# Attention with a quantised FFN inside: group 3's queries, GpSimd's x integers and bias, the turns of step 9 and two PSUM banks are placed otherwise

### What is the reference?

```python
xn = layernorm(x)
kv_c, q_c = xn @ W_kv_down, xn @ W_q_down           # 64 and 192 wide
k = [kv_c @ W_k_nope, rope(kv_c @ W_k_rope)]        # 4 groups, 128 + 64 wide
q = [q_c @ W_q_nope, rope(q_c @ W_q_rope)]          # 16 heads
attn = softmax(causal(q k^T / sqrt(192))) @ (kv_c @ W_v)
h = gelu((round(xn / sx) @ round(w1 / sw1).T) * sx * sw1 + b1)   # sx = max|xn| / 127
ffn = (round(h / sh) @ round(w2 / sw2).T) * sh * sw2 + b2        # sh = max|h| / 127
out = x + attn @ W_o + ffn
```

### What was edited?

The queries of group 3 move from the end of turn 9 to turn 11, inside the FFN, and the four products of W_v and W_o (wvo) move two turns later each. The turns of step 9 come ahead of the filling for step 10 on TensorE. GpSimd makes the x integers and adds the bias before rotation 5 (group 3's tiles 3 to 7), and the integers of w2 after it. The transposes of w2's first half go from turn 27 to turn 26, where the warm products fall from 8 to 3. The spread of the x maximum uses bank 5 in place of 7, and ScalarE copies query (2, 1) ahead of query (2, 0).

```diff
-WARM_TURNS = {3: 8, 10 + 16: 8}
+WARM_TURNS = {3: 8, 10 + 16: 3}
...
-    9: [("b", "query", (3, 0)), ("b", "query", (3, 1))],
-    11: [("a", "wvo", 0)],
-    13: [("a", "wvo", 1)],
-    15: [("a", "wvo", 2)],
-    17: [("a", "wvo", 3)],
+    11: [("a", "query", (3, 0)), ("a", "query", (3, 1))],
+    13: [("a", "wvo", 0)],
+    15: [("a", "wvo", 1)],
+    17: [("a", "wvo", 2)],
+    19: [("a", "wvo", 3)],
     20: [("a", "out", (0, 0))],
     22: [("a", "out", (0, 1))],
-    27: [("a", "w", 2), ("b", "dg", 0)],
+    26: [("a", "w", 2)],
+    27: [("b", "dg", 0)],
...
-    if kind == "kb" or (kind, k) == ("x", 0) or (i % 2 == 0 and (FFN0 <= n < FFN_END or n == NSTEP)):
+    if kind == "kb" or (kind, k) in (("x", 0), ("xmax", 0)) or (i % 2 == 0 and (FFN0 <= n < FFN_END or n == NSTEP)):
         return 5
...
-            for i in (3, 4, 5):
-                rotate(i)
+            rotate(3)
+            rotate(4)
             pool.wait_ge(S["own_rounded"], 2)
             for k in range(2):
                 pool.tensor_scalar(qx_t[:, k, 0:T], xt[:, k, :], -MAGIC, 1.0, ALU.add, ALU.mult).then_inc(S["own_ints"], 1)
                 pool.wait_ge(S["own_ints"], k + 1)
-            weight_integers(1, w2_sb, w2q, D // P, "w2q_done")
             pool.wait_ge(S["b2_in"], 32)
             pool.wait_ge(S["own_in"], 16)
             pool.tensor_tensor(acc[:, :, :], acc[:, :, :], b2_row[:, :, :], ALU.add).then_inc(S["bias_done"], 1)
             pool.wait_ge(S["bias_done"], 1)
+            rotate(5)
+            weight_integers(1, w2_sb, w2q, D // P, "w2q_done")
             rotate(6)
...
-                    for kind, k, i in jobs(n, "a"):
+                    for kind, k, i in sorted(jobs(n, "a"), key=lambda job: job[:2] == ("query", (2, 0))):
                         job(kind, k, i)
...
-                if n + 1 < NSTEP:
+                if n + 1 < NSTEP and n != FFN0 - 1:
                     fill(n + 1)
                 for kind, k, i in jobs(n, "a"):
                     job(kind, k, i)
...
                 for k in range(len(halves(STEPS[n][2])) if is_att(n) else 0):
                     turn_probabilities(n, k)
+                if n == FFN0 - 1:
+                    fill(n + 1)
```

### What did one profiled run look like?

How to read it: one execution, slowest core, us unless ns; L and a number is a source line. 1 busy time by engine, 2 the same in 40 slices (tenths; PEclk the granted TensorE clock), 3 DMA queues, 4 the chain that set the end, 5 groups by cost and what they waited for, 6 DMA issues and landing times.

```text
span 161.2 us, 2833 instructions; the slowest of 8 cores (160.9 to 161.4 us)
## 1 busy us (share of the span) xinstructions
PE 147.0 (91%) x1042; PEld 96.6 (60%) x1046; DVE 100.5 (62%) x195; ACT 87.0 (54%) x158; POOL 62.2 (39%) x70
## 2 busy tenths in 40 slices
PE   4999999978999779899869999898999999999983
PEld 3777466456656636586646544563675758666762
DVE  0666469998479777268436478878775475373311
ACT  3024231428596830969675499968576553275410
POOL 3220140299868927799002999930000500000000
PEclk9999999999999999999999999999999999999999
DMA  5889638994498070000000000000000000000000
GB/s 130 224 193 270 212 61 164 360 364 95 159 297 134 4 260 0 4 0 4 0 0 4 0 0 0 0 0 4 0 0 2 0 4 0 0 6 0 0 33 33
DMA packets 7181, 12.17 MB, mean 76 GB/s; under 512 B 3712, under 2 KB 4736, under 8 KB 6912
## 3 DMA queue, kind: packets, MB, share of 16 engines
q1 hardware_dynamic: 7168, 12.00, 27.0%
HBM read 11.21 MB, written 0.26 MB: 71 GB/s over the span
## 4 chain that ended last, share of the span: by engine, by line
PE 73%; DVE 13%; ACT 6%; issue 5%; POOL 1%; POOLq 0%; DVEq 0%
PE psum L922 62%; PE psum L1126 8%; DVE small L791 3%; ACT p_sb L617 2%; ACT gelu_win L629 2%; PE psum L1006 1%; DVE q L856 1%; DVE q_swap L854 1%; DVE q_swap L855 1%; ACT x_sb L552 1%; PE psum L933 1%; DVE small L705 1%; DVE bnst L678 1%; DVE small L725 1%; ACT xt L541 1%
## 5 line engine op out<-in xcount | busy, mean ns | idle before, releaser
L922 PE MATMUL psum<-keys,q 128*128 128x512 f32 (+3 forms) x96 | 37.7, 508 | 1.4 <-DVE q L865 0.9
L791 DVE TENSOR_REDUCE small<-psum 128x1 f32<-128x512 f32 (+7 forms) x32 | 22.9, 751 | 16.5 <-PE psum L922 16.3
L617 ACT ACTIVATE p_sb<-psum,small 128x512 f32<-128x512 f32 (+7 forms) x32 | 23.5, 741 | 6.7 <-DVE small L791 6.7
L800 DVE TENSOR_REDUCE small<-gelu_win 128x1 f32<-128x1024 f32 x16 | 19.0, 1216 | 8.9 <-ACT gelu_win L629 8.9
L354 ACT ACTIVATE pt<-psum 128x512 f32<-128x512 f32 x24 | 13.9, 596 | 17.7 <-PE psum L1126 17.7
L922 PEld LDWEIGHTS psum<-keys,q 128*128 128x128 f32 x96 | 14.9, 191 | 11.5 <-issue 9.0
L1126 PE MATMUL psum<-identf,p_sb 128*128 128x128 f32 x144 | 19.7, 277 | 1.9 <-ACT p_sb L617 1.2
L629 ACT ACTIVATE gelu_win<-psum,small 128x1024 f32<-128x1024 f32 x16 | 18.6, 1202 | 4.9 <-PE psum L922 4.4
L1126 PEld LDWEIGHTS psum<-identf,p_sb 128*128 128x128 f32 x144 | 15.8, 141 | 5.8 <-issue 4.5
L922 PE MATMUL psum<-pt,kv_tok 128*64 128x128 f32 x288 | 17.8, 275 | 0.0
L922 PEld LDWEIGHTS psum<-pt,kv_tok 128*64 128x64 f32 x288 | 15.6, 137 | 1.5 <-issue 1.5
(11 more groups left out here) (111 smaller groups left out, 223.2 us busy)
## 6 DMA issues: line engine op xcount, KB each, us to landing
w_raw<-in_w SPq DMA_DIRECT2D x2, 1024.0 KB, 9.5
wo_sb<-in_w_o SPq DMA_DIRECT2D x1, 2048.0 KB, 10.2
x_sb<-in_x SPq DMA_DIRECT2D x3, 512.0 KB, 8.8
wqn<-in_wqn_t SPq DMA_DIRECT2D x4, 384.0 KB, 7.9
tab<-in_tab_k SPq DMA_DIRECT2D x2, 512.0 KB, 6.9
wq<-in_wqr SPq DMA_DIRECT2D x4, 192.0 KB, 6.5
x_sb<-in_x SPq DMA_DIRECT2D x2, 256.0 KB, 3.3
keys<-keys SPq DMA_DIRECT2D x2, 256.0 KB, 11.0
```

What stands on the lines that cost most here:

```text
L617: ins = act.activation(p_sb[m % 2][:, c0:c0 + w], s[:, c0:c0 + w], ACT.Exp, bias=sm["mcol"][:, nb:nb + 1], accum_out=sums_of(n)[:, at:at + 1])
L791: ins = dve.tensor_reduce(sm["mcol"][:, nb:nb + 1], slot[n % 2][:, c0:c0 + w], AX.X, ALU.max, negate=True)
L800: dve.tensor_reduce(sm["hmax"][:, f:f + 1], gelu_window(c), AX.XY, ALU.max, apply_absolute_value=True)\
L922: return pe.matmul(dst, lhs, rhs, start=start, stop=stop, skip_group_check=True)
```

### How fast was the old version?

| | |
|---|---|
| time, median of 3 runs | 165.03 us (164.76 to 165.42) |
| the profiled execution's own time | 163.99 us |
| its span on the slowest core | 161.2 us (cores 160.9 to 161.4) |
| TensorE matmuls busy | 147.0 us (91%) |
| VectorE busy | 100.5 us (62%) |
| ScalarE busy | 87.0 us (54%) |
| GpSimd busy | 62.2 us (39%) |
| chain that ended last | TensorE 73%, VectorE 13%, ScalarE 6%, issue 5% |

### What did the forecast say?

TensorE was taken to bound the kernel where the change acts. The terms 2.1 + 0.5 + 0.8 + 0.5 summed to 3.9 us, taken as 3.5, giving 161.5 us, range 160.6 to 163.3.

### What happened to the run time?

Change in run time: -2.6%.

The kernel after takes 160.61 us (median of 4 executions, 160.46 to 160.67) against 164.89 us for the kernel before in the same session (median of 4). The ratio is 0.9737, 95% interval 0.9707 to 0.9767: 4.3 us faster (3.8 to 4.8), where 3.5 was forecast.

A forecast was written before the change was run, and what follows sets the result against it.

The forecast's parts named there:

- the direction: Whole kernel: faster with chance 0.90, same 0.07, slower 0.03.
- TensorE's gaps as what counts: After 86.3: TensorE bounds, busy 23.73 of 24.60 us, so closing its gaps and moving work into them gives the gain.
- ScalarE, with the query copies inside its gelu chain: Strongest opposing case: ScalarE holds TensorE through the FFN, gaps reappear, moved copies add 0.7 us: 165.7 us; slower 0.03.
- the FFN term: Step 9 and FFN: 2.1 us from waits closed at its start, 0.5 from gelu waits at its end.
- two waits of 0.4 for gelu: End of the FFN: the moved product of W_v and W_o fills most of both, 0.5 us gained.
- the softmax steps: Steps 5 and 6: bank 0.5 and swapped copies 0.6 us; dependencies in steps 6 to 9 may keep 0.3, leaving 0.8.
- the x maximum's bank: Around step 5: the other bank frees the first key product from a 1.0 us wait, the second still waits: 0.5 us.
- The swapped copies: Step 6: ScalarE's swapped copies shorten TensorE's 0.7 us wait by 0.6 us.
- steps 26 and 27: w2 transposes (0.66 us) leave step 27 and fill step 26's wait for the exponentials: 0.5 us counted.
- ScalarE's copy of w2 ahead of the next exponentials: Steps 26 and 27: this copy delays the next exponentials, so the w2 transposes (0.66 us) count only 0.5 us.
- the discount: Whole sum: 3.5 us taken instead of 3.9, as some waits return elsewhere.
- GpSimd off the path: GpSimd's reorder: rotation 5 is needed only by the attention after the FFN, more than 10 us after its end.

### Why the predicted gain was too small: terms of the sum, and a part called off the path

**The main cause.** The start of the FFN gives 3.06 of the 4.13 us that TensorE's starts show between the x maximum of step 5 and the last output product. With the group 3 queries, the products of W_v and W_o (wvo) and the turns of step 9 put back, and nothing else, the kernel took 163.34 us against 160.61, and the distance from the last x transposes to the attention after the FFN went from 29.41 back to 32.47 us, exactly the kernel before's. TensorE bounds this stretch, so each of its waits there was time; the turns of step 9 now fill the wait for the x copy (put back alone, they cost 1.09 us), and moving queries and wvo brings the other 1.97. The other parts, undone one at a time, cost 0.67 (w2 transposes in place of warm products), 0.32 (order of ScalarE's copies) and 0.07 us (bank of the maximum). Together that is 4.12 of 4.13: the parts add up.

**Right: the direction, and TensorE's gaps as what counts.** The prediction counted gaps of TensorE that close and work that moves into gaps, and said that ScalarE, with the query copies inside its gelu chain, would most likely not hold TensorE. In the FFN behind its start ScalarE is busy 18.64 of the 23.90 us in which TensorE is busy 23.47, and TensorE waits for it once, 0.43 us for the last gelu, as it did before.

**The step that failed most: the FFN term, 2.6 predicted, 3.06 measured.** The prediction took the idle times of TensorE's waits as what they cost: 0.7 for the x copy and 1.4 for the turned probabilities, and 0.5 for most of two waits of 0.4 for gelu at the end. In starts the gaps are larger. These are TensorE's rows in the kernel before:

```profile
78.88 0.59 PE L922 MATMUL psum<-qx_t,w_t 128*128 128x512 bf16 x2
80.16 0.61 PE L922 MATMUL psum<-qx_t,w_t 128*128 128x512 bf16 x2 [0.68 <-ACT qx_t L581]
80.60 1.04 PE L1126 MATMUL psum<-identf,p_sb 128*128 128x128 f32 x8
82.99 1.10 PE L922 MATMUL psum<-qc_main,wq 128*128 128x256 f32 x4 [1.35 <-DVE pt L356]
```

The filling for step 10 began at 78.88 and the turns at 80.60, 1.72 us for work that takes 0.87 when nothing waits: 0.85 lost, and not 0.7. From the turns to the queries 2.39 us passed for 0.88 of work: 1.5, and not 1.4. Of the two gelu waits one closed whole, where 2.34 us had passed for 1.83: 0.5. The other stayed as it was, so the predicted 0.5 came out by luck: it was to come from both. These three make 2.86; the last 0.2 are no wait but the same products starting closer together in their new order, which no term had, and whose cause was not tested.

An idle time is counted from the recorded end of the last matmul, and a matmul that does not wait starts 0.07 to 0.16 us ahead of that end: the last x transposes of the kernel before start at 78.42 and are recorded as 0.62 long, and the next product starts at 78.88. The wait rows lack that much, 0.17, 0.16 and 0.07 us at the three waits. The Trainium skill, in Perfetto Trace Analysis, section Tensor Engine Instruction (MATMUL, LD_WEIGHTS), says that the profiler estimates TensorE's end from the instruction's size. The 0.07 to 0.16 us fit that, but no run here tells an estimated end from matmuls that truly overlap.

**Mis-sized: the softmax steps, 0.8 predicted, 0.39 measured.** Half a microsecond was counted for the x maximum's bank, since the first of two key products no longer waits for it. The old bank put back cost 0.07. The two products take 64 rows each, on different halves of the array, and run side by side: both took 1.12 us together, and with the first one early the second still started 1.30 us behind the spread of the maximum and needed all of its own time. The Trainium skill has this in TensorEngine Tiling (Array Packing), Key Properties: different tiles of the array can execute matmuls in parallel. This trace agrees: the pair that starts together is through in 1.12 us, where the later one alone needs 1.05. The swapped copies, predicted at 0.6, gave 0.44, of which 0.12 were lost again by the end of step 8; 0.3 had been set aside for that.

**Mis-sized: steps 26 and 27, 0.5 predicted, 0.68 measured.** The transposes in the hole gave 0.50. The wait for ScalarE's copy of w2, which no term had, gave 0.50 more by starts (0.40 at the wait and 0.10 behind it). Then 0.32 were given back one step later, where TensorE now comes too early for w_row, ScalarE's copy of the row of w2's scales. From the last products of a filling to the small products that spread the reciprocals pass 0.96 us in the kernel before (first fence) and 1.28 in the kernel after (second):

```profile
121.70 1.03 PE L922 MATMUL psum<-keys,q 128*128 128x384 f32 x4
122.66 0.44 PE L922 MATMUL psum<-identf,small 128*64 128x128 f32 x4
```

```profile
118.12 1.03 PE L925 MATMUL psum<-keys,q 128*128 128x384 f32 x4
119.40 0.44 PE L925 MATMUL psum<-identf,small 128*64 128x128 f32 x4 [0.25 <-ACT w_row L603]
```

ScalarE's copy of w2 ahead of the next exponentials, which the prediction feared, delayed them by 0.03 us: they start 5.97 us behind the filling for step 26, against 5.94 before.

**Right in kind: the discount.** The prediction took 0.4 us off its sum for waits that return elsewhere. One did, the 0.32 us for w_row. Counted before anything is given back, the terms measured 3.06 for the FFN, 0.07 for the bank, 0.44 for the copies and 1.00 for steps 26 and 27, 4.57 in all; 0.44 came back as waits (0.12 and 0.32), which leaves 4.13. The prediction had 4.2, less 0.7. So the gain was forecast too small by the FFN term (0.46), by steps 26 and 27 (0.50) and by setting 0.26 too much aside, and this was partly offset by the bank and the copies, which were priced 0.43 and 0.16 too high.

**Wrong: GpSimd off the path.** The prediction looked only at when rotation 5 must be done, not at what stood behind it in GpSimd's queue. With GpSimd's old order alone put back the kernel took 165.8 us, 5.2 us more. Rotation 5 waits for the queries, which are now later, and the x integers for the FFN's second half stood behind it: TensorE waited 3.5 us for them, and on five of eight cores its granted clock fell to 0.50 (1.2 GHz) behind the wait, which cost one core another 3.0 us. The reorder is the condition under which the queries may move. The error did not show in the forecast because both were in the change.

**Not foreseen: the clock behind a short wait.** With the x maximum's old bank alone put back, one core in each of three executions had a lower mean clock (0.989); in the profiled one it fell to 1.2 GHz behind waits of 0.45 and 1.0 us around the maximum and lost 1.7 us, and the times were 160.99 to 162.42 against 160.61. The kernel before showed a core at about 0.99 in 8 of 17 executions, some 1.5 us slower than the rest (medians 165.87 and 164.35); the kernel after in none of 4. So the bank is worth little in the trace of a core whose clock stays up, and probably more in the time of the slowest of eight. The 4.13 us by starts come from cores whose clock stayed up. How much of the measured 4.3 us is the clock stays open, as the clocks of the four executions behind 164.89 are not on record.

### What carries over to other kernels?

Where one engine bounds, price a gap by the distance between its starts less the same work's distance where nothing waits, not by the idle time that the wait row shows. Before calling a reorder on another engine off the path, list what stands behind the moved wait in that engine's queue, and compare its new end with the consumer's start. And where two short products share the array by halves, waking one of them early gives nothing until the other may start too.

### What did the runs show of the hardware?

- Two waits of 0.45 and 1.0 us close together, with TensorE busy 0.55 of the 2.00 us from 56, were followed on one core of eight (the kernel after with the maximum's old bank) by a granted clock of 0.50, and on the others, with the same work and waits, by none. A wait of 3.5 us was followed by the fall on five of eight cores. On core 0 the clock was at 0.50 from 99 to 104 us and at 1.00 from 104 to 107, and TensorE had been busy without a gap from 97.83 on.
- Two 64-row products of 512 fp32 columns (four matmul rows of the trace) on two halves of the array take 1.12 us side by side, and 2.13 us when the second has to wait for a bank.
- Where nothing waits, a matmul starts 0.07 to 0.16 us ahead of the recorded end of the one before it, so an idle time is shorter than what the wait costs: 0.68, 1.35 and 0.43 us of idle time were 0.85, 1.51 and 0.50 us by starts.
- Undoing four parts one by one gave 3.06, 0.67, 0.32 and 0.07 us by distances between starts, whose sum is that of the whole within 0.01 us, while the times of the same kernels scatter by several tenths.
